# A column of ones beside each head's values, a paired drain, and a new order in the chunks

**Profile.** One profiled execution on the slowest core, in us unless ns is written; L12 is line 12 of the kernel. 1 busy time (PEld: TensorE's weight loads), 2 busy tenths in 40 slices (PEclk: granted clock), 3 DMA queues, 4 the chain that ended last, 5 costly groups with the idle time before them and its releaser, 6 DMA issues. The chain is left out here.

```text
span 745.4 us, 17944 instructions; the slowest of 8 cores (738.9 to 745.4 us)
## 1 busy us (share of the span) xinstructions
PE 641.6 (86%) x6806; PEld 365.7 (49%) x6806; DVE 542.7 (73%) x1145; ACT 528.3 (71%) x1189; POOL 399.6 (54%) x372
## 2 busy tenths in 40 slices
PE   1899898899999989986679989988999899989884
PEld 0444444444444444444368875445654465446431
DVE  2798888889898889857459995675467646773376
ACT  3699999999999999966358978554755476545520
POOL 3589888898888888864315425322432243323300
PEclk9999999999999999999999999999999999999887
DMA  8342333443322333000000000000100010001001
GB/s 261 133 165 102 113 127 128 152 161 129 128 108 109 112 121 129 2 1 1 1 1 1 1 2 3 1 1 6 61 1 1 1 66 2 0 1 66 3 0 64
DMA packets 7941, 45.94 MB, mean 62 GB/s; under 512 B 688, under 2 KB 2736, under 8 KB 3376
## 3 DMA queue, kind: packets, MB, share of 16 engines
q1 hardware_dynamic: 7856, 44.79, 16.7%
HBM read 40.07 MB, written 4.72 MB: 60 GB/s over the span
## 5 line engine op out<-in xcount | busy, mean ns | idle before, releaser
L726 PE MATMUL PS<-c_FP,c_Wd 128*64 128x288 f32 x768 | 106.5, 411 | 0.7 <-ACT c_FP L553 0.7
L351 DVE SCALAR_TENSOR_TENSOR X<-PS,c_bias_o,X 128x576 f32<-128x576 f32 x128 | 98.3, 803 | 1.8 <-PE PS L695 1.8
L383 DVE TENSOR_REDUCE c_raw<-X 128x3 f32<-128x768 f32 x96 | 87.0, 931 | 0.0
L254 POOL TENSOR_TENSOR c_hx<-X 128x1152 f32<-128x1152 f32 x32 | 84.4, 2637 | 2.3 <-DVE c_wcs L390 2.0
L1392 DVE TENSOR_REDUCE M<-PS 128x8 bf16<-128x512 f32 x72 | 46.4, 686 | 52.7 <-PE PS L1642 52.7
L713 PE MATMUL PS<-X,c_wcs 128*32 128x384 f32 (+1 forms) x768 | 77.7, 495 | 1.1 <-ACT c_FP L553 0.5
L1497 ACT ACTIVATE E<-PS 128x768 f32<-128x768 f32 x48 | 38.4, 813 | 53.9 <-PE PS L1689 53.9
L1420 DVE RECIPROCAL rec<-PS 128x384 f32<-128x384 f32 x24 | 61.4, 2558 | 18.8 <-PE PS L1720 18.8
L261 POOL TENSOR_TENSOR c_sum<-X 128x1152 f32<-128x1152 f32 x31 | 71.0, 2291 | 4.9 <-issue 4.6
L527 ACT ACTIVATE junk<-X 128x2304 bf16<-128x2304 f32 x32 | 68.9, 2153 | 1.9 <-DMA X<-in_x 1.6
L726 PEld LDWEIGHTS PS<-c_FP,c_Wd 128*64 128x64 f32 x768 | 51.4, 135 | 34.1 <-ACT c_FP L553 2.8
(11 more groups left out here) (204 smaller groups left out, 1558.8 us busy)
## 6 DMA issues: line engine op xcount, KB each, us to landing
X<-in_x SPq DMA_DIRECT2D x32, 1152.0 KB, 6.3
out<-X SPq DMA_DIRECT2D x3, 1152.0 KB, 4.2
out<-X SPq DMA_DIRECT2D x1, 768.0 KB, 3.3
c_T<-in_tables SPq DMA_DIRECT2D x1, 609.5 KB, 10.7
TM<-in_skew SPq DMA_DIRECT2D x1, 512.0 KB, 8.8
TNP<-in_skew SPq DMA_DIRECT2D x1, 384.0 KB, 11.4
out<-X SPq DMA_DIRECT2D x1, 384.0 KB, 2.3
K<-in_consts SPq DMA_DIRECT2D x1, 377.0 KB, 8.6
```

The lines of the kernel that those rows point to most:

```text
L254: p.tensor_tensor(hx[:], X[:, u % XRING, 0:N // 2], X[:, u % XRING, N // 2:N], ALU.add).then_inc(x_half, 1)
L351: v.scalar_tensor_tensor(out_rows(X1[:, b % MINE, :], half, par), PS[:, O_BANK + par:O_BANK + par + 3:2, 0:YCOLS].rearrange("p h (i w) -> ...
L383: v.tensor_reduce(raw2[:, n % 2, KK * k:KK * (k + 1)], part, axis=AX.XY, op=ALU.max)
L726: last = mm(PS[64 * h:64 * (h + 1), Y_BANK + half, Y_COLS], Wd[:, m % 2, 64 * dx:64 * (dx + 1)], FP[:, i0:i0 + 2 * per - 1:2, dx:dx + WW], ...
```

**Old kernel.**

| what | value |
|---|---|
| time, median of 3 runs | 748.12 us (747.51 to 749.53) |
| the profiled execution's own time | 747.19 us |
| its span on the slowest core | 745.4 us |
| spans of the 8 cores | 738.9 to 745.4 us |
| busy: TensorE, weight loads, VectorE, ScalarE, GpSimd | 86%, 49%, 73%, 71%, 54% |

**Task.**

```python
x = x + conv(group_norm(x))          # dynamic 3x3 convolution, 32 images, 128 channels, 48x48
x = x + attention(group_norm(x))     # Nystrom attention, 8 heads of 16, 64 landmarks, n = 2304

# attention, for each image
q, k, v = split(seq @ w_qkv)         # q scaled by d**-0.5
q_land, k_land = segment means of q, k (36 tokens each)
attn1 = softmax(q @ k_land.T)        # n x 64
attn2 = softmax(q_land @ k_land.T)   # 64 x 64
attn3 = softmax(q_land @ k.T)        # 64 x n
# z0 = attn2.T / (max over ALL images, heads and rows of the row sums, times that of the column sums)
attn2_inv = 6 Newton steps from z0
out = attn1 @ attn2_inv @ (attn3 @ v) + depthwise_conv_33(v)
out = out @ w_out + b_out
```

**Modification.**

1. Values. The values V are stored with 17 columns for each head, the last of them ones. In `values3` each head has its own matmul for each tile (32 columns of weights, of which 17 are used, by the head's 64 landmarks), in two PSUM banks. Row 16 of each result is the sum of the exponentials. The separate products with ones, GpSimd's `add_tile` and `sums3` go.
2. Division. `attn3_values` copies the undivided result out of PSUM, TensorE turns it, and VectorE divides once turned: a reciprocal of 128x4 and two products that write the block-diagonal `wbd` directly. ScalarE's copy of `wbd` goes; the results sit in bank 5 in place of banks 0 and 1.
3. The last block's `values3` is placed behind the first chunk's scores.
4. Chunks. ScalarE copies v ahead of its second exponential; TensorE places the output projection behind the landmark maxima and `pinv_values` ahead of q.
5. Drain. The landmark chains of the last two images run as one pair (statistics, projection, keys; scores, maximum and exponential one after the other in buffers of their own), and the engines' orders in the drain are rewritten.

```diff
@@ storage @@
+DV = DH + 1
-        X = sb(whole, "X", [C, XRING, N])
+        XV = sb(whole, "XV", [C, XRING * N + (NH * DV - N // NT) * NT + 2 * DH - DV])
+        VW = XV[:, (XRING - 1) * N:]
+        VP4 = VW[:, 0:NT * NH * DV].rearrange("p (t h d) -> p t h d", t=NT, h=NH)
-        VH = sb(whole, "VH", [128, NT, NH * DH])
+        VH = sb(whole, "VH", [128, NT, NH * DV])
@@ drain of the convolution, TensorE (the other engines alike) @@
+            def group_stats_pair():
+                pe.wait_ge(x1_mean, B)
+                pe.wait_ge(x1_squared, B)
+                for rows in quarters:
+                    last = mm(pS[rows, 0:8], gmat[:, rows], st[:].rearrange("p i k -> p (i k)"), start=True, stop=True)
+                last.then_inc(e_ps, 1)
+            def landmarks_pair():
...
+                mm(pL[:, 0:2 * LM], wq, x, start=True, stop=True)
+                mm(pL[:, 2 * LM:4 * LM], wk, x, start=True, stop=True).then_inc(e_land, 1)
+            def scores_pair(i):
+                pe.wait_ge(e_kbd[i], 1)
+                for h in range(2):
+                    last = mm(PS[64 * h:64 * (h + 1), (7, 6)[i], 256:512], qkp[:, 0, i, :], ...)
+                last.then_inc(e_sim[i], 1)
+                landmarks(t - 2)
+                project("k", 3)
+                group_stats_pair()
+                project("v", 3)
+                scores(t - 2)
+                landmark_max(0)
+                project("k", 4)
+                project("v", 4)
+                landmark_max(1)
+                landmarks_pair()
+                project("q", 0)
+                landmark_max(2)
+                project("k", 5)
+                scores_pair(0)
+                project("v", 5)
+                scores_pair(1)
+                landmark_max(3)
...
+                landmark_max(5)
+                project("q", 5)
+                column_sums(B // 4 - 1)
+                for h in range(NH // 2):
+                    residual(h)
@@ attention, GpSimd @@
-            def add_tile(b, u):
...
-                for u in range(NB):
-                    add_tile(b, u)
@@ attention, VectorE: attn3_values @@
-                dve.wait_ge(sums_ready, b + 1)
-                v.reciprocal(rden[:], PS[:, SUM_BANK, 0:128].rearrange("p (h m) -> p h m", h=2))
...
-                v.tensor_tensor(wt[:], PS[:, AV_BANK, 0:128].rearrange("p (h m) -> p h m", h=2), rden[:], ALU.mult).then_inc(wt_ready, 1)
+                dve.wait_ge(av_tiles, b * NB + NB)
+                v.tensor_copy(wt[:].rearrange("p (h m) -> p h m", h=2), PS[:, AV_BANK:AV_BANK + 2, 0:LM]).then_inc(wt_ready, 1)
...
+                dve.wait_ge(wt_turned, b + 1)
+                turned = PS[:, TURN_BANK, 0:128].rearrange("p (a d) -> p a d", a=PAIRS)
+                v.reciprocal(rden[:], turned[:, :, DH])
+                v.drain()
+                for h in range(2):
+                    rows = slice(LM * h, LM * (h + 1))
+                    last = v.tensor_tensor(wbd[rows].rearrange("p (a g d) -> p a g d", a=PAIRS, g=2)[:, :, h, :], turned[rows, :, 0:DH],
+                                           rden[rows].unsqueeze(2).to_broadcast([LM, PAIRS, DH]), ALU.mult)
+                last.then_inc(wbd_ready, 1)
@@ attention, ScalarE @@
-                    act.wait_ge(summed, b * NB + (u - 1))
...
                     exp1(b, c, 0)
                     if follows:
                         project(b, "k", c)
+                        project(b, "v", c)
                     exp1(b, c, 1)
-                    if follows:
-                        project(b, "v", c)
                     if c == 0:
-                        act.wait_ge(wt_turned, b + 1)
-                        a.copy(wbd[:], PS[:, 0, 0:128]).then_inc(wbd_ready, 1)
+                        act.wait_ge(w2_ps, b + 1)
+                        a.copy(W2[:], PS[:, TURN_BANK, 128:256]).then_inc(w2_ready, 1)
@@ attention, TensorE: values3, chunks @@
-                    for p, rows in enumerate(pair_rows):
-                        mm(PS[rows, AV_BANK, 0:128], VP[:, tt, 32 * p:32 * (p + 1)],
-                           E3[:, 2 * (u % 2) + t, 128 * p:128 * (p + 1)], start=(tt == 0), stop=(tt == NT - 1))
-                for p, rows in enumerate(pair_rows):
-                    last = mm(PS[rows, SUM_BANK, 0:128], K[:, K_ON:K_ON + 32], E3[:, 2 * (u % 2) + 1, 128 * p:128 * (p + 1)],
-                              start=(u == 0), stop=False)
+                    for j in range(2):
+                        for p, rows in enumerate(pair_rows):
+                            first = (tt * NH + 2 * p + j) * DV
+                            last = mm(PS[rows, AV_BANK + j, 0:LM], VW[:, first:first + ROWS],
+                                      E3[:, 2 * (u % 2) + t, LM * (2 * p + j):LM * (2 * p + j + 1)], start=(tt == 0), stop=(tt == NT - 1))
-                if c == 1:
-                    pe.wait_ge(w2_ready, b + 1)
                     scores1(b, c, True)
                     if c == 0:
+                        values3(b, NB - 1)
                         token_shift(b, NCH - 1)
-                        sums3(b)
...
                     landmark_max(b, c, 0)
+                    if c == 0:
+                        pinv_values(b)
                     project(b, "q", c)
+                    landmark_max(b, c, 1)
+                    landmark_max(b, c, 2)
+                    landmark_max(b, c, 3)
                     if c >= 1:
                         project_out(b, c - 1, True)
-                    landmark_max(b, c, 1)
-                    if c == 0:
-                        pinv_values(b)
-                    landmark_max(b, c, 2)
-                    landmark_max(b, c, 3)
                     values1(b, c)
```

More of the change, by code:

```diff
@@ L201, in out_rows @@
             return buf.rearrange("p (h i f q w) -> p h i f q w", h=2, i=BLOCKS // 4, f=2, q=2, w=WW)[:, :, :, half, par, :]
+        m3_ = lambda c: [("m3", c * PAIRS + p) for p in range(PAIRS)]
         early = [("k", 0), ("v", 0), ("k", 1), ("v", 1), ("k", 2), ("v", 2), ("k", 3), ("v", 3)]
[L204 to L207, removed]
+        late = (*m3_(0), ("k", 4), ("v", 4), *m3_(1), ("q", 0), *m3_(2), ("k", 5), ("v", 5), *m3_(3), ("q", 1), ("q", 2), *m3_(4), ("q", 3), ("q", 4),
+                *m3_(5), ("q", 5), *(("res", h) for h in range(NH // 2)), ("m3t", 0), ("m3t", 1), *(("res", h) for h in range(NH // 2, NH)))
         USE = {}
@@ L217, in rounds @@
                 one(t)
+        PAIR = (B - 2, B - 1)
+        gsegp = t_("gsegp", [C, 2])
+        kbdp = hx[:, 0:2 * NH * LM].rearrange("p (i h j) -> p i h j", i=2, h=NH)
+        free1, free2 = sum1[:].rearrange("p m s -> p (m s)"), sum2[:].rearrange("p m s -> p (m s)")
+        exp_ = [free1[:, PAIRS * LM * i:PAIRS * LM * (i + 1)].rearrange("p (a j) -> p a j", a=PAIRS) for i in range(2)]
+        xlp, qkp = free2[:, 0:2 * LM].rearrange("p (i j) -> p i j", i=2), free2[:, 2 * LM:6 * LM].rearrange("p (t i j) -> p t i j", t=2, i=2)
+        nmxp = t_("nmxp", [128, 2, PAIRS])
+        simp = [PS[:, bank, 256:512].rearrange("p (a j) -> p a j", a=PAIRS) for bank in (7, 6)]
+        e_ps, e_var, e_rstd, e_xl, e_land, e_qk = (s("e_" + n) for n in ("ps", "var", "rstd", "xl", "land", "qk"))
+        e_kbd, e_sim, e_max, e_exp, e_rc, e_xs = ([s(f"e_{n}{i}") for i in range(2)] for n in ("kbd", "sim", "max", "exp", "rc", "xs"))
         block = ph.enter_context(nc.Block())
@@ L305, in _, with spread_pair, normalise_pair, last_rounds @@
             pool.sem_inc(zeroed, 1)
+            def spread_pair():
+                wait(e_qk, 1)
+                first = PAIR[0] - FIRST
+                p.tensor_scalar(QL[:, first:first + 2, :], qkp[:, 0], QSCALE / SEG, 1.0, ALU.mult, ALU.mult)
+                p.tensor_scalar(KL[:, first:first + 2, :], qkp[:, 1], 1.0 / SEG, 1.0, ALU.mult, ALU.mult)
+                for i in range(2):
+                    p.tensor_tensor(kbdp[:, i], qkp[:, 1, i:i + 1, :].to_broadcast([128, NH, LM]),
+                                    pmask[:].unsqueeze(2).to_broadcast([128, NH, LM]), ALU.mult).then_inc(e_kbd[i], 1)
+            def normalise_pair(i):
+                wait(e_rc[i], 1)
+                p.tensor_tensor(XALL[:, PAIR[i] % (2 * MINE), :].rearrange("p (a j) -> p a j", a=PAIRS), exp_[i],
+                                RC[:, PAIR[i], :].unsqueeze(2).to_broadcast([128, PAIRS, LM]), ALU.mult).then_inc(e_xs[i], 1)
+            def last_rounds():
+                t = B - 1
+                spread_keys(t - 3)
+                x1_half_1(t - 1)
+                rstd(t)
+                x1_half_2(t - 1)
+                p.memset(VP4[:, :, :, DH:DV], 1.0)
+                p.memset(g["VW"][:, NT * NH * DV:], 0.0)
+                spread_heads(p, QBDb, QL[:, 0:1, :], g["hmask"]).then_inc(d_qbd, 1)
+                normalise(t - 3)
+                spread_keys(t - 2)
+                halo(0)
+                wait(e_var, 1)
+                p.tensor_tensor(r2[:], v2[:], mhalf[:], ALU.pow).then_inc(e_rstd, 1)
+                halo(1)
```

(182 more changed lines are left out.)

150 lines of the change are left out of this document (31 added, 119 removed).

**Estimate beforehand.** Three stretches, each with its own limit: TensorE in token blocks, VectorE in chunks once v is first, ScalarE's waits on serial chains in the drain. 748 + 4 - 4.5 - 4 - 7 = 736.5, say 737 us, range 728 to 747.

**After the run.** Change in run time: -2.4%.

The changed kernel takes 729.62 us where the kernel before takes 748.39 us beside it, a ratio of 0.9758 (95% interval 0.9719 to 0.9796): 18 to 19 us less. The forecast was 737 us, range 728 to 747.

The account below looks back on a forecast made before the run.

Parts of the forecast that it names:

- The values: Token blocks: 32 loads at 24 ns take 0.76 us against 0.62, partly hidden, 0.1 us more per block: +4 us.
- the rest of the forecast: All gains besides the values: chunks -4.5 us, division and value placement -2 and -2, drain -7; 15.5 us together.
- The 0.20 us at the end of the old block: Token blocks: TensorE runs nearly without a gap; only 0.20 us of wait for the exponential ends the block.
- GpSimd's sum: Token blocks: GpSimd's sum leaves, but TensorE was not waiting for it, so worth little.
- The order in the chunks: 15 chunks of the first three images: q starts some 0.7 us earlier, then VectorE binds; 0.3 us each, -4.5 us.
- Chunk 0: Before chunk 0: shorter division (128x4 for 128x128) and values behind the first scores, -2 us for three images.
- The place of the last block's values: Values behind the first scores: counted with the shorter division in -2 us for three images, -2 us for the last.
- The last image: Shorter division and values behind the first scores: -2 us; its token blocks were counted 0.1 us longer each.
- The drain: Convolution drain: one pair for two serial chains takes about half of ScalarE's 12.7 us waits for landmark maxima: -7 us.

**Why the prediction was right in direction and range, and 7 us too high.**

The kernel became 18 to 19 us faster because three stretches that TensorE, ScalarE and VectorE bind in turn got shorter: by the medians of the cores, three images of the attention by 9.9 us, the drain of the convolution by 5.9, the last image by 4.4; 2 us were lost elsewhere. The forecast sum was 11.5 us. The values explain most of the difference: counted as 4 us of loss, they gave 3 us (an image's blocks ahead of its chunks went from 18.58 to 17.84 us, in the last image to 17.80). That the rest of the forecast, 15.5 us of gain, is close to the 15 us of the rest as measured is partly luck: three gains were put too small and one too large, and three small losses were not forecast at all, 1.1 us ahead of the drain, 0.9 in the inverse and 0.3 for each of three images behind the chunks.

**The values (forecast +4 us): the step that failed.** The prediction took 24 ns, the spacing of the old loads, for the price of a load, and so counted 32 loads as dearer than 24. That spacing was the pace of the matmuls, not of the loads. Before, 24 instructions streamed 128 columns each; now 32 stream 64, two thirds of the columns, and the 32 loads took 0.49 us in all, 15 ns each by the mean. When the same 32 instructions were made to stream 128 columns, the loads took 0.81 us, 25 ns each, the blocks grew by 0.3 us and the kernel took 740.76 us. So columns set the pace here, and the block fell by about 0.1 us in place of rising by 0.1. The amount comes out of the single records: matmuls and loads go in fours, 109 ns apart with 128 columns and 56 ns with 64, and the loads run two fours ahead. Of the 24 old loads four fours came at the old pace, 0.44 us, and of the 32 new ones six at the new pace, 0.33 us. A block without a token shift could not fall further: it now takes 1.89 us and waits for the exponential, and the scores of an image's first two blocks, with no values between them, already began 1.89 us apart in the kernel before. (The 0.20 us at the end of the old block, which the prediction took for a wait for the exponential, was mostly not one: the exponential had ended 0.16 us before the scores began.)

The layout with 17 columns has a price that was not forecast. Behind the chunks the residual products read the values at the new pitch, and the stretch from the last chunk's values to the next image went from 13.33 to 13.62 us; in the kernel with the values, their layout, their sums and the division as before it was 13.33 us again.

On the loads themselves: the Trainium skill, page "TensorE: Matmul & The Clock Gate", section "LDWEIGHTS (loading the stationary operand)", gives a load as its columns divided by 1.2 in ns, which is 27 ns for 32 columns. As an estimate from that page, 32 loads one behind the other would take 0.85 us; the trace has 0.49, and the measurement decides. The page "TensorEngine Tiling (Array Packing)", section "Key Properties", says that different tiles can load weights and multiply in parallel. The trace agrees with that: one load lasts 110 ns, yet the four loads for the four outputs of 32 rows start within 21 ns. No run puts the four outputs into the same rows, so that their places are the reason is not shown here.

**GpSimd's sum (forecast: worth little): right.** The prediction held that TensorE was not waiting for GpSimd's additions. With the sum kept and waited for as before, the kernel took 729.01 us, an image 73.74 us against 73.71.

**The order in the chunks (forecast -4.5 us): right mechanism, somewhat small.** ScalarE copied v behind its second exponential, and q's product waited 0.66 us for it. With v first the reciprocals stand 7.16 us apart in place of 7.58, and VectorE binds, as forecast, in a chain that runs to and fro between it and TensorE. Measured between the values of chunk 0 and of chunk 5, five chunks take 35.82 us against 37.69, so 5.6 us for three images. With the old order alone put back, they took 37.69 us again and the kernel 740.51 us; that run put back the orders of ScalarE and of TensorE together, so their shares are not shown.

**Chunk 0 (forecast -2 us for three images): undersized, for one reason that the prediction did not see.** The prediction priced the shorter division and the last block's values behind the first scores. But two chains meet at the first values of the chunks: the copy of v, q and the product of the inverse on one side; sum, division, turn and the product of the inverse on the other. Cutting either alone leaves the other. Against an image of 77.04 us, the new chunk order alone gave 75.31, the new values and division alone 76.48, both together 73.71: 3.3 us, where the two single gains add to 2.3. The surplus lies in chunk 0. From the first work behind the token blocks (the last block's values before, the first chunk's scores after) to chunk 0's own values it was 7.45 us before, 7.59 with the new chunk order alone, 7.23 with the new values and division alone, and 6.45 with both, so 3 us for three images. No run varies the division alone.

**The place of the last block's values (forecast as part of those 2 us): wrong, it is worth nothing.** With these values put back ahead of the first chunk's scores, an image took 73.58 us against 73.71. The next exponential waits for a copy that comes behind both pieces.

**The last image (forecast -2 us, and its blocks +1): undersized.** With values, sums and division as before and all else changed it took 64.8 us; the changed kernel takes 59.8. Its blocks fell by 0.8 us, and most of the gain is the way from the first work behind the token blocks to the first values of the chunks: on the slowest core before, 697.68 to 706.30, 8.62 us; on the slowest core after, 686.09 to 691.27, 5.18 us. Before, TensorE waited 1.90 us for the divided tile, its granted clock was 0.84 from 698.5 to 704.4 and 0.66 from there to 716.7, and the second chunk's scores waited for W2, the product of the inverse as ScalarE copies it out:

```profile
700.29 0.96 DVE L1410 RECIPROCAL rden<-PS 128x128 f32<-128x128 f32 x1 [2.52 <-PE PS L1636]
...
702.13 0.30 PE L1697 MATMUL PS<-K,wt 128*128 128x128 f32 x1 [1.90 <-DVE wt L1415]
702.88 1.07 PE L1707 MATMUL PS<-wbd,ZT 64*64 64x32 f32 x16 [0.45 <-ACT wbd L1553]
704.39 1.66 PE L1686 MATMUL PS<-X,KBD 32*128 32x384 f32 x8 [0.45 <-ACT W L1560]
```

After, the clock is 1.00 from 686.1 to 690.25 and falls to 0.83 only behind it (to 700.1), and the scores no longer wait for W2's copy:

```profile
688.55 0.18 DVE L1522 RECIPROCAL rden<-PS 128x4 f32<-128x4 f32 x1 [0.42 <-PE PS L1793]
...
689.50 0.66 PE L1802 MATMUL PS<-wbd,ZT 64*64 64x32 f32 x16 [0.99 <-DVE wbd L1526]
...
690.20 0.27 ACT L1664 COPY W<-PS 128x128 f32<-128x128 f32 x1
690.25 0.93 PE L1784 MATMUL PS<-XV,KBD 32*128 32x384 f32 x8
```

The division that stood here before was a reciprocal of 0.96 us and two products of 0.29, ahead of the turn; the product of the inverse took 1.07 us at the lower clock, 0.66 after. Three other cores of the kernel before still had the full clock for that product (0.66 us) and took 8.21 us for the same stretch, so most of the 3.4 us is the shorter chain's; no run separates the rest.

**The drain (forecast -7 us): right, a little large.** From its first product of v to the last residual product it went from 48.4 to 42.4 us. The prediction gave the pair of landmark chains half of ScalarE's waits for the maxima of the scores; these fell from 12.7 us in four places to 3.5 in two. With the drain alone put back, it took 47.6 us and the kernel 735.99 us. About 0.9 us of it is given back by the median in the inverse behind it.

**What to carry to other kernels.**

The spacing of instructions in a busy stream is a pace, not a price: before counting 32 loads at the spacing of 24, ask what the stream waits for, and count the columns if the matmuls keep the array busy. Where two chains meet, look at both before pricing the cut of one; the two cuts together can be worth more than the sum of each alone. And a wait that two orders of the same pieces share makes their order free.

**What was not expected of the hardware.**

The inverse behind the drain, with the same instructions, took two lengths: 70.6 us on some cores and about 72.5 on others of the same execution. The granted clock of its first stretch tells them apart. Core 0 of the changed kernel, 72.5 us, and core 1, 70.6 us (stretch, length, then busy time and instructions of PE, PEld, DVE, ACT, POOL, granted clock):

```profile
374.50:385.00 10.50, 8.43 (x40) 6.81 (x39) 5.19 (x22) 3.53 (x7) 0.00 (x0) 0.68 0.00 1
```

```profile
371.40:385.00 13.60, 9.87 (x75) 8.07 (x74) 9.25 (x31) 7.72 (x16) 3.14 (x4) 1.00 0.00 1
```

So core 0 spent part of that stretch at 1.2 GHz in place of 2.4. The other cores were not all spared: cores 1 and 5 had their slow stretch in the first image instead, which took 74.9 and 76.2 us at a mean granted clock of 0.98 and 0.96 over it, against 73.7 us at 1.00 on cores 0 and 3. Core 4 had a short one in each, core 2 none. So the median of the inverse alone understates what the lower clock costs behind this drain. With the drain as before, all eight cores took 70.5 to 70.7 us in the inverse and 73.7 to 73.8 in the first image; with the paired drain and the old values none of them fell there either. What decides it was not found.
